# Flamingo block on 8 cores: tokens normalised and the query table scaled on ScalarE, tokens loaded later, values and low score products moved in the first stretch

## The chip, the cores and the metric

The kernel runs on the 8 NeuronCores of one Trainium2 chip. Each core handles 2 of the 16 batch entries and all the weights; the cores exchange nothing. Its time is the device time of one execution, that of the slowest core. Names: TensorE is PE (weight loads PEld), VectorE DVE, ScalarE ACT, GpSimd POOL; SyncE (SP) issues every DMA.

## What is computed

A gated cross-attention block followed by a gated mixture of experts, in fp32:

```python
x = x + tanh(g_xattn) * attention(layernorm(x), ctx_1024, Wq, Wk, Wv, Wo, rel_pos_bias, mask)
x = x + tanh(g_ffn) * moe(layernorm(x), gate_w, w1, b1, w2, b2)

# attention: 16 query heads, 4 key heads, D = 64; 256 tokens attend to 1601 context rows
Q, K, V = split(layernorm(x) @ Wq), split(ctx @ Wk), split(ctx @ Wv)
Q, K = rope(Q), rope(K)
scores = Q @ K.T / 8 + rel_pos_bias[:, |i - j| clipped]
out = softmax(where(mask, scores, -1e9)) @ V @ Wo
# moe: softmax gate over 8 experts, the best 2, gelu between w1 and w2
```

## The kernel before

Each engine has its own program, written out by hand; engines meet at semaphores only, and an engine executes its instructions in the order written. All loads go through SP's one queue.

After the first stretch there are 8 units (2 entries x 4 key heads). Unit u takes 13 steps t of 128 context rows: PE makes the scores in two products ("high" and "low", `scores`), DVE adds the position bias to the first five steps, ACT takes the exponential, PE multiplies by the values, POOL sums. Meanwhile the unit prepares the next one: 32 products of keys and queries (`chunk`) from which DVE takes each row's maximum. That maximum goes by a small DMA (`max_row`) into an extra row of the queries, so that the high score product subtracts it. The first high product of a unit waits for that DMA (`max_in`).

The first stretch does this for unit 0 alone. In its order:

- SP loads the mask, biases, the identity, context part 0 of entry 0 (512 KB), the key weights `wk` (256 KB), the tokens X (256 KB, rows of 512 B), the gates, the rope table for key rounds 0 and 1 (512 KB), context part 1 (288 KB), the table for rounds 2 and 3, and the first half of the query weights `wq` (512 KB). Later it waits for `q_hi` (the queries in fp16) ahead of `queries_first(0)`; behind that wait stand the other copies of keys and queries, the second half of `wq`, `wo`, the bias window of unit 1 (1536 KB), both context parts of entry 1 (800 KB), and last `max_row(0)`.
- Pair 0 of the key heads takes 11 "rope rounds" (`prep_round(0, r)`): PE makes six products of 256 columns in a bank of a ring of three, DVE multiplies them by the rope table (L1062), POOL adds the halves (L449). Rounds 0 to 6 are keys; rounds 7 to 10 are queries, and need the turned tokens and the query table `rq`.
- The tokens: DVE takes their variance ahead of round 0 (`token_variance`), ACT makes 1/std by Ln and Exp (`rstd_of`), DVE normalises after round 0 (`token_norm`, four instructions at L1158), PE turns them after round 3, ACT and DVE split them in high and low halves.
- DVE scales `rq` for both entries by `anyb` (L1299, L1303), and makes the low halves of `wq` (after round 2) and of the value weights `wv` (after round 10; L1040).
- ACT makes fp16 high halves: `context_high`, `weight_high` (L533), `key_high` (L556), a direct copy for the first head (L560), queries (L564, L572).
- PE then makes two of six value rounds (`values`), 32 chunks with the other four value rounds between them, the turn of the maxima, three rope rounds of pair 1 and the low and high products of step 0 (`first_scores`). Its bank ring gives these three rope rounds the banks pa0, pa1, op. Chunks of unit 1 use pa0 and pa1 in turn; a bank is taken again when DVE has multiplied from it.

Of the kernel before, what the change touches and what calls it, by code (L numbers as in the profile page):

```python
# [43 lines left out]
TT = B * QT  # L44
# [39 lines left out]
V_AHEAD, V_FIRST = 2, 6  # L84
# [37 lines left out]
def flamingo_block(nc, x, ctxT, mask, g_x, g_f, wq, wk, wv, wo2, bias_f, bias_far, gateT, w1, b1T, w2, b2,  # L122
# [8 lines left out]
    with ctx:  # L131
        def sb(name, shape, dt=F32):
            return ctx.enter_context(nc.sbuf_tensor(name, shape, dt))
# [37 lines left out]
        rstd = sb("rstd", [128, TT])  # L171
        gates_in = sb("gates_in", [128, 2])
# [58 lines left out]
        def maxima_bank(v, i):  # L231
# [7 lines left out]
            ln_stats ln_mv ln_var ln_log ln_rstd xn_up xt_ps xt_hi xt_lo  # L239
# [14 lines left out]
        def _(sp):  # L254
# [101 lines left out]
            sp.dma_start(ident[:, :], ident_in).then_inc(s["ident_in"], 16)  # L356
            context(0, 0)
            sp.dma_start(wk_f, wk).then_inc(s["wk_in"], 16)
            sp.dma_start(X[:, :, :], x.rearrange("b (q p) d -> p (b q) d", p=128)).then_inc(s["x_in"], 16)
# [3 lines left out]
            context(0, 1)  # L363
            rope_keys(2, 4)
# [165 lines left out]
        def _(act):  # L530
# [18 lines left out]

            def key_high(q, h):  # L550
                k0, n, done = KHALVES[h]
                act.wait_ge(s["rope_add"], ROUNDS * q + done)
                if h == 0 and q:
                    act.wait_ge(s["k1_in"], copied(q))
                    act.wait_ge(s["k2_in"], 64 * q)
                act.activation(khp[:, k0:k0 + n], kr[:, k0:k0 + n], ACT.Copy).then_inc(s["k_hi"], 1)  # L556
# [97 lines left out]
            weight_high(wk_hl[:, 0], wk_f, "wk_in", "wk_hi")  # L654
            act.wait_ge(s["gates_in"], 32)
# [3 lines left out]
            context_high(0, 1)  # L659
# [4 lines left out]
            keys_direct(0)  # L664
            weight_high(wv_hl[:, 0], wv_f, "wv_in", "wv_hi")
# [4 lines left out]
            query_high(0)  # L670
            for v in range(V_FIRST):
                values_out(0, v, ("mp", "op")[v % 2])
# [50 lines left out]
        def _(pe):  # L723
            frees = {}

            def take(bk, *read_out):

                if bk in frees:
                    pe.wait_ge(*frees[bk])
                frees[bk] = read_out  # L730
# [30 lines left out]
            def values(b, v, bk):  # L761

                take(bk, s["v_sb"], VROUNDS * b + v + 1)
                for i, t in enumerate(range(2 * v, min(2 * v + 2, KT))):
                    r, k = rows(t), slice(t * 128, t * 128 + rows(t))
                    last = three(bank[bk][0:r, i * 256:i * 256 + HKV * D], ctx_hl[:, 0, k], ctx_hl[:, 1, k],
                                 wv_hl[:, 0], wv_hl[:, 1])
                last.then_inc(s["v_ps"], 1)
# [184 lines left out]
            pe.wait_ge(s["wv_hi"], 1)  # L953
            pe.wait_ge(s["wv_lo"], 1)
            for v in range(V_AHEAD):
                values(0, v, ("mp", "op")[v % 2])
            pe.wait_ge(s["init_pool"], 2)
            for i in range(PA):
                chunk(0, i)
                if i % 8 == 4 and V_AHEAD + i // 8 < V_FIRST:  # L960
                    values(0, V_AHEAD + i // 8, ("mp", "op")[(V_AHEAD + i // 8) % 2])
            turn_maxima(0)
            for r in range(AHEAD):
                prep_round(1, r, ring[r])
            first_scores(0)
# [65 lines left out]
        def _(dve):  # L1031
# [120 lines left out]
            def token_norm(a, z, n):  # L1152
                dst = xn_first if n == 1 else xn_second
                if n == 3:
                    dve.wait_ge(s["xt_ps"], 2)
                dve.wait_ge(s["ln_rstd"], n)
                for j in range(a, z):
                    last = dve.tensor_scalar(dst[:, j - a, :], X[:, j, :], mv[:, j, 0:1], rstd[:, j:j + 1],  # L1158
                                             ALU.subtract, ALU.mult)
                last.then_inc(s["xn_up"], 1)  # L1160
# [123 lines left out]
            for r in range(KROUNDS):  # L1284
                prep_round(0, r, ring[r % 3])
                if r == 0:
                    token_norm(0, TT, 1)
                    context_low(0, 1)
                if r == 1:
                    dve.wait_ge(s["any_ps"], 1)  # L1290
                    dve.tensor_copy(anyb[:, :], mp[:, 0:B]).then_inc(s["anyb_up"], 1)
                if r == 2:
                    weight_low(wq_hl[:, 1, 0], wq_f[:, 0], wq_hl[:, 0, 0], "wq_hi", "wq_lo")
                if r == 4:
                    turned_low(0, TT * 128, 1)

            dve.wait_ge(s["rq_in"], 16)
            dve.wait_ge(s["anyb_up"], 1)
            dve.tensor_scalar(rq[:, 0], rq_in, anyb[:, 0:1], None, ALU.mult).then_inc(s["rq_up"], 1)  # L1299
            for r in range(KROUNDS, ROUNDS):  # L1300
                prep_round(0, r, ring[r % 3])
            weight_low(wv_hl[:, 1], wv_f, wv_hl[:, 0], "wv_hi", "wv_lo")
            dve.tensor_scalar(rq[:, 1], rq_in, anyb[:, 1:2], None, ALU.mult).then_inc(s["rq_up"], 1)  # L1303
            for i in range(PA):
                chunk(0, i)
            maxima(0)
            maxima_out(0)
            for r in range(AHEAD):
                prep_round(1, r, ring[r])

            dve.wait_ge(s["gates_up"], 1)
            dve.tensor_scalar(gates[:, 0:1], gates[:, 0:1], SUM_UNIT, None, ALU.mult).then_inc(s["gates_up"], 2)
            bias_first(0, 0)
            bias_first(0, 1)
# [122 lines left out]
```

## Time and profile before

| | us |
|---|---|
| median of 3 runs (lowest 419.59, highest 451.07) | 420.41 |
| the profiled execution, its own time | 421.13 |
| its span on the slowest core (core 7); the other cores 413.4 to 418.5 | 419.3 |

| engine | busy us | share of the span |
|---|---|---|
| PE | 382.8 | 91% |
| DVE | 280.9 | 67% |
| POOL | 280.8 | 67% |
| ACT | 195.2 | 47% |

Times in the rows are microseconds from the start of the span, and the rows are of core 7 unless a core is named. Busy shares are averages over the whole span; the change touches its first 60 us only, so those are read instruction by instruction.

### The profile page before, as it was taken

The page shows a single profiled execution, that of the slowest core. Times are in us where ns is not written, and L with a number is a line of the kernel's source. Part 1 is how long each engine was busy: PE and PEld are TensorE (multiplying, and loading weights), DVE is VectorE, ACT ScalarE, POOL GpSimd, SP SyncE. Part 2 cuts the span into 40 slices and gives each one's busy share as a digit, 9 for nine tenths or more (in the row PEclk, how much of TensorE's full clock was granted, in tenths as well). Part 3 has the DMA queues.
Part 4 walks back from the last instruction along what each step waited for, and adds up shares of the span by engine and source line. Part 5 has one row for each costly group of instructions (what it writes and reads, how often), then busy time and mean ns, then how long its engine had stood idle before and what let it go on. Part 6 is the DMA issues. An engine that isn't in the chain of part 4 may idle for free.

```text
span 419.3 us, 5894 instructions; the slowest of 8 cores (413.4 to 419.3 us)
## 1 busy us (share of the span) xinstructions
PE 382.8 (91%) x2016; PEld 175.4 (42%) x2016; DVE 280.9 (67%) x701; ACT 195.2 (47%) x271; POOL 280.8 (67%) x142
## 2 busy tenths in 40 slices
PE   0578879999999999999999999999999979889997
PEld 0354433333334333443442333223233223579996
DVE  6789777877686968386868786774874837523322
ACT  4262333345533543465326343533634576597541
POOL 9174237987999797758777977997799898110000
PEclk9988589999999999999999999999999999999999
DMA  6768900514400360304004506403201010000000
GB/s 154 226 184 201 232 39 2 155 75 116 151 2 1 78 191 0 78 0 152 0 1 91 180 2 175 150 3 114 87 2 50 2 50 2 0 2 2 14 2 13
DMA packets 13525, 31.17 MB, mean 74 GB/s; under 512 B 2052, under 2 KB 3342, under 8 KB 13496
## 3 DMA queue, kind: packets, MB, share of 16 engines
q1 hardware_dynamic: 13496, 30.80, 26.2%
q8 instruction: 16, 0.26, 0.3%
q14 instruction: 13, 0.11, 0.1%
HBM read 22.72 MB, written 0.33 MB: 55 GB/s over the span
## 4 chain that ended last, share of the span: by engine, by line
PE 70%; DVE 11%; ACT 4%; DMA 4%; issue 4%; POOL 4%; SPq 2%; DVEq 0%; POOLq 0%; ACTq 0%
PE op L833 20%; PE pa L784 10%; PE st L808 9%; PE st L813 9%; PE pa L923 6%; PE mp L734 3%; DMA stage<-in_wq 3%; POOL esum L466 2%; PE mp L736 2%; PE mp L849 2%; PE mp L735 2%; DVE junk L1094 2%; DVE pm L1097 2%; PE mp L860 2%; DVE st L1119 2%
## 5 line engine op out<-in xcount | busy, mean ns | idle before, releaser
L466 POOL TENSOR_TENSOR esum<-esum,E 128x1024 f32<-128x1024 f32 (+1 forms) x83 | 195.4, 2354 | 22.8 <-ACT E L595 15.4
L595 ACT ACTIVATE E<-st 128x1024 f32<-128x1024 f32 (+1 forms) x104 | 106.3, 1024 | 161.7 <-PE st L813 92.0
L833 PE MATMUL op<-E,V 128*64 128x512 f32 (+1 forms) x416 | 111.7, 620 | 0.0
L1097 DVE TENSOR_REDUCE pm<-pa 128x1 f32<-128x481 f32 x112 | 70.3, 652 | 17.8 <-PE pa L784 17.6
L808 PE MATMUL st<-Q,K 66*128 66x512 f16 (+1 forms) x208 | 77.3, 382 | 3.2 <-ACT E L595 1.9
L813 PE MATMUL st<-Q,K 128*128 128x512 f16 (+1 forms) x208 | 78.2, 382 | 0.0
L784 PE MATMUL pa<-K,Q 65*128 65x320 f16 x224 | 75.6, 338 | 0.6 <-issue 0.2
L1094 DVE CUSTOM_DVE_ANT_0 junk<-pa,WB 128x320 f32<-128x320 f32 x112 | 54.2, 490 | 19.2 <-PE pa L784 13.8
L1119 DVE SCALAR_TENSOR_TENSOR st<-WB,anyb,st 128x512 f32<-128x512 f32 (+1 forms) x48 | 48.0, 1017 | 16.5 <-PE st L808 15.6
L784 PEld LDWEIGHTS pa<-K,Q 65*128 65x128 f16 x224 | 21.7, 97 | 67.7 <-DVE pm L1094 37.3
L808 PEld LDWEIGHTS st<-Q,K 66*128 66x128 f16 (+1 forms) x208 | 20.6, 99 | 41.8 <-ACT E L595 21.9
L833 PEld LDWEIGHTS op<-E,V 128*64 128x64 f32 (+1 forms) x416 | 21.3, 135 | 31.9 <-issue 27.2
L461 POOL TENSOR_TENSOR esum<-E 128x1024 f32<-128x1024 f32 x8 | 18.9, 2359 | 19.7 <-ACT E L595 19.7
L648 ACT ACTIVATE arena<-st,b_sb 128x256 f32<-128x256 f32 x64 | 25.1, 484 | 14.6 <-PE st L736 14.6
L923 PE MATMUL pa<-arena 128*128 128x128 f32 x256 | 30.9, 275 | 0.0
L813 PEld LDWEIGHTS st<-Q,K 128*128 128x128 f16 (+1 forms) x208 | 20.2, 100 | 24.6 <-issue 5.1
L923 PEld LDWEIGHTS pa<-arena 128*128 128x128 f32 x256 | 29.7, 192 | 0.2
L1261 DVE SCALAR_TENSOR_TENSOR X<-pa,wsel,X 128x128 f32<-128x128 f32 x32 | 9.7, 346 | 25.6 <-PE pa L923 25.6
L449 POOL TENSOR_TENSOR arena<-arena 128x256 f32<-128x256 f32 (+1 forms) x14 | 9.9, 724 | 13.7 <-DVE arena L1062 13.7
L734 PE MATMUL mp<-arena 128*128 128x256 f16 (+2 forms) x56 | 15.2, 278 | 3.7 <-issue 1.7
L734 PE MATMUL st<-xnT,arena 128*128 128x256 f16 x64 | 17.5, 273 | 1.0 <-ACT arena L648 1.0
L473 POOL TENSOR_TENSOR arena<-arena 128x1024 f16<-128x1024 f32 (+1 forms) x8 | 13.8, 1728 | 5.8 <-ACT arena L556 5.8
(158 smaller groups left out, 474.4 us busy)
## 6 DMA issues: line engine op xcount, KB each, us to landing
WB<-bias_rel SPq DMA_DIRECT2D x8, 1536.0 KB, 8.0
K<-arena SPq DMA_DIRECT2D x23, 200.1 KB, 3.9
Q<-arena SPq DMA_DIRECT2D x23, 128.0 KB, 2.4
stage<-in_w SPq DMA_DIRECT2D x4, 512.0 KB, 3.7
arena<-in_w SPq DMA_DIRECT2D x4, 512.0 KB, 6.4
arena<-in_ctxT SPq DMA_DIRECT2D x2, 512.0 KB, 10.2
arena<-in_rope_k SPq DMA_DIRECT2D x2, 512.0 KB, 12.7
stage<-in_wq SPq DMA_DIRECT2D x2, 512.0 KB, 9.7
```

The costliest lines, as they stand in the source:

```text
L466: pool.tensor_tensor(acc[0:r], acc[0:r], E[0:r, n % ERING, :], ALU.add).then_inc(s["sum_up"], 1)
L595: act.activation(E[0:r, n % ERING, :], stp[n % 2][0:r, :], ACT.Exp).then_inc(s["e_up"], 1)
L648: act.activation(hid[n % HBUF][:, c * M:(c + 1) * M], stp[n % 2][:, c * M:(c + 1) * M], ACT.Gelu, bias=b1_sb[:, e * HC + c:e * HC + c + 1] ...
L734: pe.matmul(o, ah, bh, start=True, stop=False)
L784: pe.matmul(bank[bk][:, 0:n], Q1[0:MROW + 1, g, hq * 128:(hq + 1) * 128], K1[0:MROW + 1, g, k0:k0 + n], start=True, stop=True).then_inc(s[ ...
L808: last = pe.matmul(o, K1[0:XROW + 1, g, k], Q1[0:XROW + 1, g, cols], start=first, stop=not first)
L813: last = pe.matmul(o, K2[:, g, k], Q2[:, g, cols], start=first, stop=not first)
L833: last = pe.matmul(op[hf * D:hf * D + D, :], V[0:r, b, t, g * D:(g + 1) * D], E[0:r, n % ERING, hf * 512:hf * 512 + 512], start=(t == 0), ...
L923: last = pe.matmul(bank[bk][:, j * 128:(j + 1) * 128], hid[n % HBUF][:, t], W2[:, w], start=(c == 0), stop=(c == HC - 1))
L1094: dve.tensor_tensor_reduce(junk[:, i % 2, 0:n], src, WB[v % 2][:, j, a:a + n], 1.0, -3.0e38, ALU.add, ALU.max, pm[:, hq, c:c + 1]).then_in ...
L1097: dve.tensor_reduce(pm[:, hq, c:c + 1], src, AX.X, ALU.max).then_inc(s["pa_max"], 1)
L1119: dve.scalar_tensor_tensor(p3, WB[u % 2][:, j0:j0 + nj, t * 128:t * 128 + w], anyb[:, b:b + 1], p3, ALU.mult, ALU.add).then_inc(s["bias_do ...
```

## The change

It edits the first stretch in six places:

- SP: `wk` ahead of context part 0, and X behind context part 1, so also behind the gates and the first rope table.
- ACT normalises the four token tiles as `Identity(rstd * x + shift)`. DVE only makes `shift = -mean * rstd`, after round 0 and the low half of context part 1. On ACT, context part 1 comes ahead of the gates.
- ACT scales the query table: entry 0 after the first half of the keys and its direct copy, entry 1 after the queries.
- DVE makes the low half of `wv` after chunk 3.
- PE makes no value round ahead of the chunks; five stand after chunks 8, 13, 18, 23 and 28, the sixth behind rope round 1 of pair 1.
- The low products of step 0 come ahead of the rope rounds of pair 1; the third of these rounds moves behind the high products, from bank op to bank pa0, and on DVE behind the bias of step 0.

```diff
-V_AHEAD, V_FIRST = 2, 6
+V_CHUNKS, V_FIRST = {8: 0, 13: 1, 18: 2, 23: 3, 28: 4}, 6
@@ sync
+            sp.dma_start(wk_f, wk).then_inc(s["wk_in"], 16)
             context(0, 0)
-            sp.dma_start(wk_f, wk).then_inc(s["wk_in"], 16)
-            sp.dma_start(X[:, :, :], x.rearrange("b (q p) d -> p (b q) d", p=128)).then_inc(s["x_in"], 16)
             for i, g in enumerate((g_x, g_f)):
                 sp.dma_start(gates_in[:, i:i + 1], g.partition_broadcast(128)).then_inc(s["gates_in"], 16)
             rope_keys(0, 2)
             context(0, 1)
+            sp.dma_start(X[:, :, :], x.rearrange("b (q p) d -> p (b q) d", p=128)).then_inc(s["x_in"], 16)
             rope_keys(2, 4)
@@ scalar
+            def query_table(b):
+                act.wait_ge(s["rq_in"], 16)
+                act.wait_ge(s["anyb_up"], 1)
+                act.activation(rq[:, b], rq_in, ACT.Copy, scale=anyb[:, b:b + 1]).then_inc(s["rq_up"], 1)
...
             weight_high(wk_hl[:, 0], wk_f, "wk_in", "wk_hi")
+            context_high(0, 1)
             act.wait_ge(s["gates_in"], 32)
...
             rstd_of(0, TT, 1)
-            context_high(0, 1)
+            act.wait_ge(s["ln_shift"], 1)
+            for j in range(TT):
+                last = act.activation(xn_first[:, j, :], X[:, j, :], ACT.Identity, bias=shift[:, j:j + 1], scale=rstd[:, j:j + 1])
+            last.then_inc(s["xn_up"], 1)
             weight_high(wq_hl[:, 0, 0], wq_f[:, 0], "wq0_in", "wq_hi")
...
             keys_direct(0)
+            query_table(0)
             weight_high(wv_hl[:, 0], wv_f, "wv_in", "wv_hi")
...
             query_high(0)
+            query_table(1)
@@ tensor
+                if b == v == 0:
+                    pe.wait_ge(s["wv_hi"], 1)
+                    pe.wait_ge(s["wv_lo"], 1)
...
-            pe.wait_ge(s["wv_hi"], 1)
-            pe.wait_ge(s["wv_lo"], 1)
-            for v in range(V_AHEAD):
-                values(0, v, ("mp", "op")[v % 2])
...
-                if i % 8 == 4 and V_AHEAD + i // 8 < V_FIRST:
-                    values(0, V_AHEAD + i // 8, ("mp", "op")[(V_AHEAD + i // 8) % 2])
+                if i in V_CHUNKS:
+                    values(0, V_CHUNKS[i], ("mp", "op")[V_CHUNKS[i] % 2])
             turn_maxima(0)
-            for r in range(AHEAD):
-                prep_round(1, r, ring[r])
-            first_scores(0)
+            for hf in range(2):
+                scores(0, 0, hf, 0)
+            prep_round(1, 0, ring[0])
+            prep_round(1, 1, ring[1])
+            values(0, V_FIRST - 1, "op")
+            for hf in range(2):
+                scores(0, 0, hf, 1)
+            prep_round(1, 2, ring[0])
@@ vector
-                    token_norm(0, TT, 1)
                     context_low(0, 1)
+                    dve.wait_ge(s["ln_rstd"], 1)
+                    dve.scalar_tensor_tensor(shift[:, :], mv[:, :, 0], -1.0, rstd[:, :], ALU.mult, ALU.mult)\
+                       .then_inc(s["ln_shift"], 1)
...
-            dve.wait_ge(s["rq_in"], 16)
-            dve.wait_ge(s["anyb_up"], 1)
-            dve.tensor_scalar(rq[:, 0], rq_in, anyb[:, 0:1], None, ALU.mult).then_inc(s["rq_up"], 1)
             for r in range(KROUNDS, ROUNDS):
                 prep_round(0, r, ring[r % 3])
-            weight_low(wv_hl[:, 1], wv_f, wv_hl[:, 0], "wv_hi", "wv_lo")
-            dve.tensor_scalar(rq[:, 1], rq_in, anyb[:, 1:2], None, ALU.mult).then_inc(s["rq_up"], 1)
             for i in range(PA):
                 chunk(0, i)
+                if i == 3:
+                    weight_low(wv_hl[:, 1], wv_f, wv_hl[:, 0], "wv_hi", "wv_lo")
             maxima(0)
             maxima_out(0)
-            for r in range(AHEAD):
-                prep_round(1, r, ring[r])
+            prep_round(1, 0, ring[0])
+            prep_round(1, 1, ring[1])
+            bias_first(0, 0)
+            bias_first(0, 1)
+            prep_round(1, 2, ring[0])
```

## Rows read from the trace of the kernel before

**Rows 1.** Spans and granted TensorE clock of two cores
```profile
core 1: 416.0 us, clock 0.971
core 7: 419.3 us, clock 0.972
```

**Rows 2.** PE's timeline, first high score products, core 1 then core 7: start, duration
```profile
52.13 1.46 PE L808 MATMUL st<-Q,K 66*128 66x512 f16 x3 [2.73 <-DMA Q<-mT]
...
55.61 0.82 PE L808 MATMUL st<-Q,K 66*128 66x512 f16 x3 [1.31 <-DMA Q<-mT]
```

**Rows 3.** The chain of waits, 0 to 130 us: start, duration, what
```profile
50.02 5.55 DMA Q<-mT
...
60.85 0.28 PE mp L734
```

**Rows 4.** SP's timeline: the first copy behind the wait for the queries
```profile
31.64 0.48 SPq L310 DMA_DIRECT2D Q<-arena  x1
```

**Rows 5.** Contexts of entry 1 (L259), then the copy of rows 4: time to landing
```profile
L259 SPq DMA_DIRECT2D arena<-in_ctxT x2: 500/1083/1666, 40.4 to 40.9; - x2
...
DMA to landing us min/median/max: 14.3/14.4/14.5
...
DMA to landing us min/median/max: 2.2/2.2/2.2
```

**Rows 6.** One stretch: busy per engine, granted clock, DMA share, GB/s
```profile
48.00:53.00 5.00, 3.76 (x18) 2.64 (x19) 2.78 (x6) 1.39 (x2) 2.85 (x2) 0.50 0.98 285
```

**Rows 7.** DVE's timeline in the rope rounds: start, duration, line, count
```profile
12.96 0.85 DVE L1145 BATCH_NORM_STATS2 stats<-X 128x6 f32<-128x128 f32 x4
...
14.12 0.17 DVE L1150 TENSOR_SCALAR std<-mv 128x4 f32<-128x4 f32 x1
16.95 0.69 DVE L1062 TENSOR_TENSOR arena<-pa,arena 128x512 f32<-128x512 f32 x1 [2.66 <-DMA arena<-in_rope_k]
17.56 1.56 DVE L1158 TENSOR_SCALAR arena<-X,mv,rstd 128x128 f32<-128x128 f32 x4
19.04 0.75 DVE L1035 TENSOR_TENSOR arena<-arena 128x577 f16<-128x577 f32 x1
...
21.57 1.40 DVE L1040 SCALAR_TENSOR_TENSOR arena<-stage,arena 128x1024 f16<-128x1024 f32 x1 [0.52 <-ACT arena L533]
22.89 1.27 DVE L1062 TENSOR_TENSOR arena<-pa,arena 128x512 f32<-128x512 f32 x2
...
25.48 0.97 DVE L1299 TENSOR_SCALAR arena<-rden,anyb 128x512 f32<-128x512 f32 x1
26.49 0.69 DVE L1062 TENSOR_TENSOR arena<-pa,arena 128x512 f32<-128x512 f32 x1
```

**Rows 8.** ACT's timeline in the same stretch
```profile
17.57 0.69 ACT L541 ACTIVATE arena<-arena 128x577 f16<-128x577 f32 x1 [0.71 <-DMA arena<-in_ctxT]
20.48 1.06 ACT L533 ACTIVATE arena<-stage 128x1024 f16<-128x1024 f32 x1 [2.22 <-DMA stage<-in_wq]
...
26.32 0.40 ACT L533 ACTIVATE arena<-esum 128x256 f16<-128x256 f32 x1
...
30.58 1.04 ACT L572 ACTIVATE arena<-arena 128x1024 f16<-128x1024 f32 x1
```

**Rows 9.** Groups by line: an ACT instruction with a bias per partition
```profile
L648 ACT ACTIVATE arena<-st,b_sb 128x256 f32<-128x256 f32 x64 | 25.1, 484 | 14.6 <-PE st L736 14.6
```

**Rows 10.** DVE's timeline: first chunk of unit 0, then step 0 of unit 0
```profile
32.31 0.49 DVE L1094 CUSTOM_DVE_ANT_0 junk<-st,WB 128x320 f32<-128x320 f32 x1 [1.80 <-issue]
...
57.36 0.48 DVE L1094 CUSTOM_DVE_ANT_0 junk<-pa,WB 128x320 f32<-128x320 f32 x1
...
58.18 1.28 DVE L1119 SCALAR_TENSOR_TENSOR st<-WB,anyb,st 128x1024 f32<-128x1024 f32 x1
```

**Rows 11.** PE's timeline: the low products of step 0
```profile
53.25 1.06 PE L813 MATMUL st<-Q,K 128*128 128x512 f16 x2
```

**Rows 12.** Core 1 in unit 0, one stretch, columns as in rows 6
```profile
56.00:58.00 2.00, 2.00 (x7) 0.61 (x4) 1.56 (x2) 1.07 (x2) 0.00 (x0) 0.50 0.00 0
```

More of the change, by code:

```diff
@@ L171, in flamingo_block @@
         rstd = sb("rstd", [128, TT])
+        shift = sb("shift", [128, TT])
         gates_in = sb("gates_in", [128, 2])
@@ L238, in flamingo_block @@
             ctx_hi ctx_lo wk_hi wk_lo wq_hi wq_lo wq1_up wq1_lo wv_hi wv_lo
-            ln_stats ln_mv ln_var ln_log ln_rstd xn_up xt_ps xt_hi xt_lo
+            ln_stats ln_mv ln_var ln_log ln_rstd ln_shift xn_up xt_ps xt_hi xt_lo
             rope_ps rope_mul rope_two rope_add k_hi direct_up k_lo q_hi q_lo v_ps v_sb
@@ L1152, in token_norm @@
             def token_norm(a, z, n):
-                dst = xn_first if n == 1 else xn_second
                 if n == 3:
@@ L1157, in token_norm @@
                 for j in range(a, z):
-                    last = dve.tensor_scalar(dst[:, j - a, :], X[:, j, :], mv[:, j, 0:1], rstd[:, j:j + 1],
+                    last = dve.tensor_scalar(xn_second[:, j - a, :], X[:, j, :], mv[:, j, 0:1], rstd[:, j:j + 1],
                                              ALU.subtract, ALU.mult)
@@ L1295, in _ @@
                     turned_low(0, TT * 128, 1)
-            dve.wait_ge(s["rq_in"], 16)
-            dve.wait_ge(s["anyb_up"], 1)
-            dve.tensor_scalar(rq[:, 0], rq_in, anyb[:, 0:1], None, ALU.mult).then_inc(s["rq_up"], 1)
             for r in range(KROUNDS, ROUNDS):
                 prep_round(0, r, ring[r % 3])
-            weight_low(wv_hl[:, 1], wv_f, wv_hl[:, 0], "wv_hi", "wv_lo")
-            dve.tensor_scalar(rq[:, 1], rq_in, anyb[:, 1:2], None, ALU.mult).then_inc(s["rq_up"], 1)
             for i in range(PA):
                 chunk(0, i)
+                if i == 3:
+                    weight_low(wv_hl[:, 1], wv_f, wv_hl[:, 0], "wv_hi", "wv_lo")
             maxima(0)
             maxima_out(0)
-            for r in range(AHEAD):
-                prep_round(1, r, ring[r])
+            prep_round(1, 0, ring[0])
[3 more added lines that the diff above has]
+            prep_round(1, 2, ring[0])
             dve.wait_ge(s["gates_up"], 1)
             dve.tensor_scalar(gates[:, 0:1], gates[:, 0:1], SUM_UNIT, None, ALU.mult).then_inc(s["gates_up"], 2)
-            bias_first(0, 0)
-            bias_first(0, 1)
             for u in range(UNITS):
```

## Prediction

> **What bounds the kernel now.** I read the spans first, then PE's timeline for the first high score product of unit 0, because everything in the change lies ahead of it. Core 7 starts that product at 55.61 and ends at 419.3, core 1 starts at 52.13 and ends at 416.0 [rows 1, 2]: 363.7 and 363.9 us remain. The cores differ by when they start unit 0, and hardly by what follows. So the question is when the first high product starts on the slowest core, and what steps 0 and 1 of unit 0 then cost.
>
> The chain of waits says what starts it: a DMA, the row of maxima, issued at 50.02 and 5.55 us under way [rows 3]. It carries 2 KB. The copy at 31.64, issued on an idle queue, landed in 2.2 us [rows 4, 5]; this one took over 5. What stood ahead of it: the second context part of entry 1, issued at 40.9, landed 14.5 us later, at 55.4, and the row of maxima at 50.02 + 5.55 = 55.57 [rows 3, 5]. The DMA engines were 98% busy from 48 to 53 [rows 6]. The row of maxima lands at the end of a backlog, and would have landed then had it been issued three microseconds earlier.
>
> The backlog begins where SP passes its wait for the fp16 queries: ACT makes them from 30.58 to 31.62 [rows 8], SP issues at 31.64 [rows 4], and the backlog is through 55.57 - 31.64 = 23.9 us later. The true chain is therefore rope rounds, fp16 queries, backlog, high products; chunks and maxima run beside the backlog. On core 7 the rope rounds in turn wait for the first rope table at 16.95 (2.66 us idle) and for the high half of `wq`, at 21.57 [rows 7].
>
> **The change, part by part.** The sum is made on core 7 against its own 421.13 us, which is 0.72 above the median of 420.41; I shift it by that at the end.
>
> *Tokens later.* Context part 1 landed at 17.57 [rows 8]. X now takes the last place among the same transfers, so it should land then; the rope table and context part 1 land earlier. But DVE still waits for X and takes the variance ahead of rope round 0. That work lasted from 12.96 to 14.29 [rows 7], so 1.33 us; from 17.57 it ends at 18.90, where round 0 before started at 16.95.
>
> *Normalising on ACT.* After that DVE does round 0 (0.61, from 16.95 to 17.56), the low context half (0.67, from 19.04 to the next start at 19.71, taken at its busy 0.75 less the overlap), and the shift, as small as the variance's last instruction (0.17) [rows 7]: 18.90 + 0.61 + 0.67 + 0.17 = 20.35. Ln and Exp fit beside round 0. Then ACT normalises. No row has this instruction; the nearest are 128x256 without pointer operands at 0.40 [rows 8] and with one at 0.484 [rows 9]. Four of 128 columns cost at least four times 0.25, and at most four times 0.48, unoverlapped: 1.0 to 1.9 us. I take 1.5, near the row with a pointer because these have two. It takes the place of 1.56 us on DVE [rows 7]. ACT is free at 21.9.
>
> The Trainium skill (ScalarE: Activation LUTs, Rules for kernel authors) says to put adds and multiplies on VectorE rather than ScalarE, which speaks against this move. Its section on what a table load costs charges an instruction 186 ns plus 0.833 ns a column plus 93 ns a pointer, with 93 overlapped; as an estimate that is 1.64 us for the four, and the sum would be 0.14 larger. No run here has the instruction yet.
>
> Behind it on ACT stands the high half of `wq`. It started at 20.48, as its DMA landed, and took 1.06 [rows 8]. Now it runs from 21.9 to 22.96, so DVE's low half, and rope round 3 behind it, come 22.97 - 21.57 = **1.4 us later** [rows 7]. Bounds: 0 where X lands 1.4 earlier, by about 16, and 1.8 with the dear normalisation. The earlier rope table gives nothing back, since DVE waits for X in front of it; the 1.56 us that DVE saves go into that wait.
>
> *The query table on ACT.* Before, from round 3 at 22.89 to round 7 at 26.49 there were 3.6 us, 0.97 of them DVE's own scaling [rows 7]. Now DVE reaches round 7 that much earlier, but waits for ACT, whose scaling is queued behind the first half of the keys and its direct copy. Those ended before at 26.32, where the next instruction starts [rows 8]. A scaling of 128x512 lies between 577 columns at 0.69 and 256 at 0.40 [rows 8], with a pointer as in rows 9: 0.5 to 0.75, I take 0.7. So 26.32 + 0.7 = 27.02 against 26.49: **0.55 us later** (0.35 to 0.6). Rounds 7 to 10, POOL's additions and the fp16 copy follow unchanged. The wait of SP passes at 31.64 + 1.4 + 0.55 = 33.6, the backlog is through at 57.5: 1.95 later. Entry 1's table, on ACT behind the queries, is needed only by unit 4, at no cost.
>
> *Values spread, low half of `wv` in the chunks.* DVE loses the second scaling too, 0.97 by the first one's row [rows 7], and PE no longer puts two value rounds ahead of the chunks. With round 7 at 28.45, round 10 ends 1.8 + 0.69 later, near 31.0, and the chunks start there rather than at 32.31 [rows 10]; the low half of `wv`, 0.6 by its size against the 1.40 of rows 7, stands inside. The maxima are issued 0.7 earlier, at 49.3. This is worth nothing while the backlog lasts to 57.5: the cover is 57.5 - 2.2 - 49.3 = 6 us. One value round and the low products move inside the same wait and cost nothing there.
>
> *Third rope round behind the high products.* Before, DVE multiplied it during the wait for the maxima. Now it comes after the bias of step 0, at 57.36, and takes 0.61 as round 0 did; in its bank pa0 the first chunk of unit 1 must wait for it. So PE makes chunks 0 and 1 only after, and DVE, which took them at once from 57.36 on, waits about 0.3 for each before the bias of step 1 at 58.18 [rows 7, 10]. That bias feeds the exponential, the value eviction and PE at 60.85 [rows 3], from where PE stays busy. Price 0.6 + 2 x 0.3 = 1.2 at full clock. At half clock PE takes twice as long for each product: three first products took 1.46 on core 1 and 0.82 on core 7 [rows 2]. The two handovers then cost 1.2, the score products 0.6 more: 2.4. PE waits longer for the maxima than before, so I take the middle, **1.8**. The lower bound is 0.6, the multiply alone.
>
> **Sum.** 1.4 + 0.55 + 1.8 = 3.75 us later: 421.13 + 3.75 = 424.9 for the profiled kind of run, 424.9 - 0.7 = **424.2** against the median. From the bounds, 0 + 0.35 + 0.6 = 0.95 to 1.8 + 0.6 + 2.4 = 4.8: 421.4 to 425.2, and with the 0.72 by which one execution lies above the median, to 425.9.
>
> **Rivals.**
> - *The row of maxima doesn't queue* (faster). If its 2 KB pass the backlog, it lands at 49.3 + 2.2 = 51.5, and PE's work ahead sets the start: the low products ended at 54.31 [rows 11], the same amount of work (a value round for a rope round) starts 0.7 earlier, so 53.6 instead of 55.61. With 1.2 for the third round: 2.0 - 1.2 = 0.8 less, 419.6. For it: chunks do start earlier. Against it: rows 3 and 5. It decides from the point where the landing is under about 4 us after issue. The Trainium skill (DMA: Bandwidth & Descriptors, Queues, rings and completion order) has a DMA's semaphore wait for every earlier write of its DMA engine; by that rule this rival falls, and the 14.5 us of rows 5 agree.
> - *The rope chain isn't late*: X lands early, by 16, or ACT has its work done in DVE's shadow. Then only the third round is left: 420.41 + 1.2 = 421.6. For it: on another core, with less in the way of its DMAs, X may land earlier. Against it: core 7's 17.57, and the slowest core counts.
> - *Half clock through unit 0* (slower). PE now waits some 4 us before the high products; core 1, which had waited 2.73, ran at 0.50, 1.2 GHz, from 56 to 58 [rows 2, 12]. PE-bound work takes double, so a microsecond of it at 0.50 costs half of one. Beyond 2% it needs over 9 us more of it than now: 424.2 + 4.7 = 429. Against it: both cores need 363.7 to 363.9 from there, so it hardly cost core 1 anything.
>
> **How the numbers follow.** Forecast 0.66, no queueing 0.15, chain not late 0.14, half clock 0.05. The range 419.4 to 426.4 takes in the forecast's own range (421.4 to 425.9), the rival at 421.6 and the edge of that at 419.6; left out are the half clock, half of the faster rival and a little of the forecast. Faster or slower by 2%, 8.4 us, is about what a measurement can tell from no change: faster 0.02, same 0.93, slower 0.05 for the half clock.
>
> **What would show it.** Right: DVE idle before the variance until X lands near 17.5; the high half of `wq` starting on ACT behind four normalisations; DVE idle before round 7; the maxima issued earlier and landing later, 7 us or more under way. Wrong: X landing by 16, SP's first query copy at or before 31.6, or the maxima landing within 4 us of their issue.

## The result, and the profile after

| | before | after |
|---|---|---|
| median us | 420.15 | 422.71 |
| ratio to before, 95% interval | | 1.0064, 1.0038 to 1.0091 |
| slowest core of the profiled execution | core 7, 419.3 | core 1, 421.0 |

The change costs 2.7 us by the ratio, 1.6 to 3.8 by its interval. That is within 2%. Before was run again beside it, hence 420.15 where 420.41 stood ahead. The ratios leave out the executions in which the cores of a die ran longer at a lower clock, such as the 451.07 of the first table; the medians keep them.

Because the slowest core changes from one execution to the next, the table that carries the reading is a mean over the eight cores of one profiled execution of each kernel, read from the timelines of SP, DVE and PE. "Rest" is the span less the start of the first high product.

| mean over 8 cores, us | before | after |
|---|---|---|
| SP issues the first query copy | 29.74 | 31.25 |
| DVE starts the first chunk of unit 0 | 29.91 | 29.51 |
| SP issues the row of maxima | 47.63 | 49.64 |
| PE starts the first high product | 52.85 | 54.24 |
| row issued to product started | 5.22 | 4.61 |
| PE idle just ahead of the product | 1.42 | 0.96 |
| rest to the end | 363.57 | 364.77 |
| span | 416.43 | 419.01 |

Of 2.6 us in the mean span, 1.4 have come by the first high product and 1.2 come behind it. The rows are shown on core 1, the slowest. Spans and clocks, to be held against [rows 1]:

```profile
core 1: 421.0 us, clock 0.959
core 3: 415.7 us, clock 0.975
core 6: 416.8 us, clock 0.967
```

SP's timeline: the first query copy and the row of maxima, which answer to [rows 4] and [rows 3].

```profile
33.19 0.48 SPq L311 DMA_DIRECT2D Q<-arena  x1
...
50.84 0.73 SPq L331 DMA_DIRECT2D Q<-mT  x1
```

ACT's timeline ([rows 8]): the four normalisations, the high half of `wq` behind them, entry 0's query table, the fp16 queries.

```profile
20.25 1.66 ACT L668 ACTIVATE arena<-X,shift,rstd 128x128 f32<-128x128 f32 x4 [1.43 <-DVE shift L1304]
21.82 1.04 ACT L534 ACTIVATE arena<-stage 128x1024 f16<-128x1024 f32 x1
...
27.47 0.71 ACT L554 ACTIVATE arena<-rden,anyb 128x512 f32<-128x512 f32 x1
...
32.13 1.04 ACT L578 ACTIVATE arena<-arena 128x1024 f16<-128x1024 f32 x1
```

DVE's timeline ([rows 7, 10]): the statistics of the tokens, the shift, the low half of `wq`, round 7 waiting for the table, the first chunk, the low half of `wv`, then step 0 of unit 0 with the third rope round (57.95) between the bias of step 0 and the chunks of unit 1.

```profile
16.99 0.87 DVE L1161 BATCH_NORM_STATS2 stats<-X 128x6 f32<-128x128 f32 x4 [3.97 <-DMA X<-in_x]
...
19.53 0.69 DVE L1304 SCALAR_TENSOR_TENSOR shift<-mv,rstd 128x4 f32<-128x4 f32 x1
...
22.89 1.22 DVE L1056 SCALAR_TENSOR_TENSOR arena<-stage,arena 128x1024 f16<-128x1024 f32 x1 [1.41 <-ACT arena L534]
...
28.21 0.69 DVE L1078 TENSOR_TENSOR arena<-pa,arena 128x512 f32<-128x512 f32 x1 [1.50 <-ACT arena L554]
...
30.74 0.49 DVE L1110 CUSTOM_DVE_ANT_0 junk<-st,WB 128x320 f32<-128x320 f32 x1
...
32.71 1.43 DVE L1056 SCALAR_TENSOR_TENSOR arena<-esum,arena 128x256 f16<-128x256 f32 x1
...
56.63 1.42 DVE L1135 SCALAR_TENSOR_TENSOR st<-WB,anyb,st 128x512 f32<-128x512 f32 x2 [2.27 <-PE st L823]
57.95 0.68 DVE L1078 TENSOR_TENSOR arena<-pa,arena 128x512 f32<-128x512 f32 x1
59.48 0.49 DVE L1110 CUSTOM_DVE_ANT_0 junk<-pa,WB 128x320 f32<-128x320 f32 x1 [0.78 <-issue]
...
60.55 0.49 DVE L1110 CUSTOM_DVE_ANT_0 junk<-pa,WB 128x320 f32<-128x320 f32 x1 [0.56 <-PE pa L799]
60.96 1.28 DVE L1135 SCALAR_TENSOR_TENSOR st<-WB,anyb,st 128x1024 f32<-128x1024 f32 x1
```

PE's timeline: a chunk held up by the low half of `wv`, a value round's first product, the first high products ([rows 2]), and the first chunk of unit 1.

```profile
34.69 0.43 PE L799 MATMUL st<-K,Q 65*128 65x320 f16 x1 [1.47 <-DVE pm L1110]
34.91 0.42 PE L746 MATMUL mp<-arena 128*128 128x256 f16 x1
...
56.20 0.60 PE L823 MATMUL st<-Q,K 66*128 66x512 f16 x2 [1.69 <-DMA Q<-mT]
...
58.78 0.43 PE L799 MATMUL pa<-K,Q 65*128 65x320 f16 x1 [1.02 <-DVE arena L1078]
```

Four stretches of core 1, with the columns of [rows 6] (length; busy time of PE, its weight loads, DVE, ACT and POOL; granted clock, DMA share, GB/s): chunks, then unit 0.

```profile
38.00:42.00 4.00, 4.00 (x18) 2.20 (x16) 3.62 (x12) 0.60 (x1) 0.00 (x0) 0.50 1.02 224
42.00:46.00 4.00, 4.00 (x16) 1.97 (x15) 3.14 (x9) 1.20 (x2) 0.00 (x0) 0.50 0.99 233
...
58.00:62.00 4.00, 3.22 (x10) 1.59 (x11) 2.65 (x8) 1.02 (x1) 3.44 (x4) 0.50 0.00 0
62.00:66.00 4.00, 4.00 (x17) 1.50 (x16) 3.39 (x6) 1.89 (x3) 2.35 (x1) 0.71 0.00 0
```

What to see: the rope chain is late on this core, as the prediction worked it out for core 7 (X at 16.99, `wq` behind four normalisations, DVE idle 1.50 for the table, the query copy at 33.19). Core 7 itself has X at 15.06 and the copy at 31.25. The chunk stage, from 30.74 to 50.84, lasts 20.1 us, and in the mean of the table 20.1 against 17.7 before. In unit 0 the bias of step 0 ends at 58.05, and that of step 1 begins at 60.96, 2.9 later: the third round and two handovers at a granted clock of 0.50, which is 1.2 GHz.

### The profile page after: what moved, and what is told of

Same layout as the page of the kernel before. It is cut to its first block, busy times and chain, and to the rows that moved or that the text cites. A ratio compares the mean times of both kernels' runs of the same rounds, so it can differ in the third digit from the quotient of the medians.

```text
span 421.0 us, 5896 instructions; the slowest of 8 cores (415.7 to 421.0 us)
## 1 busy us (share of the span) xinstructions
PE 384.7 (91%) x2016; PEld 177.2 (42%) x2016; DVE 278.3 (66%) x696; ACT 198.2 (47%) x277; POOL 279.0 (66%) x142
## 4 chain that ended last, share of the span: by engine, by line
PE 72%; DVE 7%; ACT 5%; issue 2%; DVEq 0%; ACTq 0%
PE op L848 20%; PE pa L799 11%; PE st L823 10%; PE st L828 10%; PE pa L938 6%; PE mp L746 3%; PE mp L864 2%; PE mp L747 2%; PE mp L748 2%; DVE st L1135 2%; PE mp L875 2%; ACT E L601 1%; PE st L746 1%; PE st L748 1%; PE st L747 1%
## 5 line engine op out<-in xcount | busy, mean ns | idle before, releaser
L823 PE MATMUL st<-Q,K 66*128 66x512 f16 (+1 forms) x208 | 78.4, 387 | 2.7 <-DMA Q<-mT 1.7
L828 PE MATMUL st<-Q,K 128*128 128x512 f16 (+1 forms) x208 | 79.3, 388 | 0.0
L746 PE MATMUL pa<-arena 128*128 128x256 f16 (+1 forms) x16 | 5.7, 361 | 14.9 <-DVE arena L1056 13.1
L746 PE MATMUL st<-xnT,arena 128*128 128x256 f16 x64 | 17.5, 273 | 1.0 <-ACT arena L654 1.0
L748 PE MATMUL st<-xnT,arena 128*128 128x256 f16 x64 | 17.4, 273 | 0.0
```

The lines of the kernel that those rows point to most:

```text
L746: pe.matmul(o, ah, bh, start=True, stop=False)
L748: return pe.matmul(o, ah, bl, start=False, stop=True)
L823: last = pe.matmul(o, K1[0:XROW + 1, g, k], Q1[0:XROW + 1, g, cols], start=first, stop=not first)
L828: last = pe.matmul(o, K2[:, g, k], Q2[:, g, cols], start=first, stop=not first)
```

## The experiments

Ratios are to the kernel before, with 95% intervals; 0.1% is 0.42 us. Means are those of the table above, taken in the same way.

**E1, tokens early again (from after).** X goes in front of the gates, and ACT's context part behind the variance.

```diff
             context(0, 0)
+            sp.dma_start(X[:, :, :], ...)
...
             context(0, 1)
-            sp.dma_start(X[:, :, :], ...)
```

> The kernel after, with the tokens loaded where the kernel before loads them, and ACT taking context part 1 behind 1/std as before; all else as after. Theory (DVE's wait for the tokens makes the normalisation, the high half of wq and so the fp16 queries late): SP's first query copy comes about 1.0 us earlier than in the kernel after (mean over the cores 30.2 instead of 31.2), and the time falls by as much, 422.7 to about 421.8. Rival (the four normalisations on ACT are late whatever the load order, as the shift stands behind context part 1 on DVE): first query copy within 0.3 of 31.2, time 422.4 to 422.9.

Measured: 422.97, ratio 1.0055 (1.0036 to 1.0073). X is there at 12.96 for DVE's statistics, not at 14.93 as on after's mean, and the query copy comes at 30.33, 0.92 earlier than in after. The first high product is 0.26 earlier, the rest is 364.76. The copy moved as it should; the time did not follow, within intervals of about 1 us.

**E2, entry 0's query table back on DVE (from after).**

```diff
-            query_table(0)
...
+            dve.tensor_scalar(rq[:, 0], rq_in, anyb[:, 0:1], None, ALU.mult).then_inc(s["rq_up"], 1)
             for r in range(KROUNDS, ROUNDS):
```

> The kernel after, with the query table of entry 0 scaled on DVE where the kernel before has it (entry 1 stays on ACT). Theory: round 7 no longer waits for ACT's queue, 0.97 on DVE against a wait of 1.5: fp16 queries 0.5 earlier, time about 422.2. Rival (the work only changes engines, DVE being as full as ACT there): fp16 queries no earlier or 0.4 later, time 422.7 to 423.1.

Measured: 422.75, 1.0061 (1.0038 to 1.0084); query copy 31.39, so 0.14 later than with the table on ACT. But X came 0.70 later in this execution (15.63 against 14.93 on the mean). Counted from X, the copy follows after 15.76 where after has 16.33, so the table's move to ACT did make it 0.57 later. The time does not show it.

**E3, the third rope round alone (from before).** Low products first, the third round behind the high ones, in PE's order and in DVE's.

```diff
             turn_maxima(0)
-            for r in range(AHEAD):
-                prep_round(1, r, ring[r])
-            first_scores(0)
+            for hf in range(2):
+                scores(0, 0, hf, 0)
+            prep_round(1, 0, ring[0])
+            prep_round(1, 1, ring[1])
+            for hf in range(2):
+                scores(0, 0, hf, 1)
+            prep_round(1, 2, ring[0])
```

> The kernel before, with only this taken from the change: low products of step 0 ahead of the rope rounds of pair 1, the third of these rounds behind the high products, in bank pa0. Theory (its multiply and two late chunks stand on DVE between the bias of step 0 and that of step 1): from the first high product to the end about 1.2 us more than before (mean 363.6 to 364.8), time 420.2 to 421.4. Rival (PE starts the high products one round sooner and unit 0 has slack): no change or 0.5 less, 419.7 to 420.3.

Measured: 422.6, 1.0054 (1.0034 to 1.0074), 2.3 us, more than was expected. The first product comes 0.5 earlier on the mean (52.37), the rest is 365.91, 2.3 longer. DVE's timeline of its slowest core, core 7: the bias of step 0, the third round, two chunks each after a wait, the bias of step 1.

```profile
53.43 1.41 DVE L1123 SCALAR_TENSOR_TENSOR st<-WB,anyb,st 128x512 f32<-128x512 f32 x2 [2.33 <-PE st L808]
55.17 0.69 DVE L1066 TENSOR_TENSOR arena<-pa,arena 128x512 f32<-128x512 f32 x1 [0.33 <-PE pa L736]
56.71 0.49 DVE L1098 CUSTOM_DVE_ANT_0 junk<-pa,WB 128x320 f32<-128x320 f32 x1 [0.79 <-issue]
...
57.77 0.49 DVE L1098 CUSTOM_DVE_ANT_0 junk<-pa,WB 128x320 f32<-128x320 f32 x1 [0.56 <-PE pa L784]
58.19 1.28 DVE L1123 SCALAR_TENSOR_TENSOR st<-WB,anyb,st 128x1024 f32<-128x1024 f32 x1
```

From the end of the first bias, 54.84, to the start of the second 3.35 us pass, where before two chunks stood there, from 57.36 to 58.18, 0.82 [rows 10]. That is 2.5 more at this place, beside 2.3 in time.

**E4, the backlog cut (from before).** The constants and the contexts of entry 1 are issued behind the row of maxima.

```diff
+            bias_window(1)
+            max_row(0)
             for dst, src in (...constants...):
                 sp.dma_start(dst, src).then_inc(s["const_in"], 16)
-            bias_window(1)
             context(1, 0)
             context(1, 1)
-            max_row(0)
```

> The kernel before, with SP issuing the constants (wo, gate, b1, b2) and both context parts of entry 1 behind the row of maxima of unit 0 rather than ahead of it; all else as before. Theory (the row of maxima lands when the transfers ahead of it are through): it lands 2 to 3.5 us after its issue instead of 4.3 to 5.9, PE's idle time ahead of the first high product (mean 1.3 over the cores) goes, and PE's own work ahead of it becomes the bound: time 420.2 to about 418.9. Rival (a 2 KB row doesn't queue, its 5 us are latency): it lands as late as before, time 420.2.

Measured: 418.1, 0.9937 (0.9911 to 0.9962), 2.6 us faster. SP's timeline of core 2, then PE's:

```profile
49.02 0.73 SPq L330 DMA_DIRECT2D Q<-mT  x1
...
51.60 0.80 SPq L259 DMA_DIRECT2D arena<-in_ctxT  x2
```

```profile
52.59 0.81 PE L808 MATMUL st<-Q,K 66*128 66x512 f16 x3
```

Row issued to product is 3.39 on the mean instead of 5.22, and PE idles ahead of it on no core. The row did wait for the transfers in front of it. PE's own work, rope rounds and low products, now ends last.

**E5, the third round ahead again (from after),** in PE's order and DVE's, in bank `mp`.

```diff
             values(0, V_FIRST - 1, "op")
+            prep_round(1, 2, "mp")
             for hf in range(2):
                 scores(0, 0, hf, 1)
-            prep_round(1, 2, ring[0])
```

> The kernel after, with the third rope round of pair 1 ahead of the high products again (bank mp instead of op, which the sixth value round has there), on PE and on DVE; all else as after. Theory A (the forecast's sum: the late fp16 queries cost as well as the third round): what follows the first high product goes back from 364.8 to about 363.6, the first high product stays at 54.2 or comes a little later (PE has one round more ahead of it): 421.4 to 422.0. Theory B (the third round is all of it, as it alone gave 2.4 on the kernel before, and the late queries cost nothing): 420.2 to 420.6.

Measured: 421.65, 1.0029 (1.0012 to 1.0046), so 1.5 us under after by the ratios and 1.1 by the medians. This is what theory A expected, and the interval of the difference is about 1.3 either way. The rest falls from 364.77 to 362.95, and the first product comes 1.1 later (55.33).

**E6, the change with the backlog cut,** E4's edit on after.

```diff
+            max_row(0)
             for dst, src in (...constants...):
...
             context(1, 1)
-            max_row(0)
```

> The kernel after, with the constants and both context parts of entry 1 issued behind the row of maxima of unit 0, as in the cut of the kernel before. Theory (the fp16 queries no longer count, the end of the chunks does; in the kernel after the maxima were issued at 49.6 on average, in the cut kernel before at 48.6): first high product 3.3 us after the issue, 52.9, and 364 from there: about 420.4, so over 2 us slower than the cut kernel before. Rival (with the backlog gone the change's earlier chunks come out): maxima issued at 47.5 or earlier, time 417.5 or less, faster than the cut kernel before.

Measured: 420.93, 1.0011 (0.9999 to 1.0024). By the ratios it gains 2.2 on after, but stays 3.1 behind E4: the first product at 52.98 is 1.0 later than E4's (51.99) and the rest 0.6 longer. With PE idle ahead of the product on no core, the maxima are still issued 0.8 later than in E4 (49.42 against 48.60).

**E7, E4's edit on E3,** the same lines moved.

```diff
+            max_row(0)
...
             context(1, 1)
-            max_row(0)
```

> The kernel before with the backlog cut and the third rope round behind the high products. Theory (PE's work ahead of the high products is now the bound, so PE gains a round, 1.28 at half clock, and DVE loses about 1.2 at full clock behind it): within 0.5 of the cut kernel alone, 417.7 to 418.6. Rival (the third round costs 2.4 wherever it stands behind the high products): 419.5 or more.

Measured: 419.31, 0.998 (0.9962 to 0.9998), 1.8 above E4 by the ratios and between the two expectations. PE's start gains 1.3 on E4 (50.72), the rest loses 1.5 (364.77). With the wait gone the third round is still dearer behind the products than ahead of them.

**E8, two rope rounds among the chunks (from E4).** PE makes them while DVE reduces chunks.

```diff
+                if i in (16, 24):
+                    prep_round(1, i // 8 - 2, ring[i // 8 - 2])
             turn_maxima(0)
-            for r in range(AHEAD):
-                prep_round(1, r, ring[r])
+            prep_round(1, 2, ring[2])
             first_scores(0)
```

> The kernel before with the backlog cut, and PE making the first two rope rounds of pair 1 behind chunks 16 and 24 (banks pa0 and pa1, DVE multiplying them behind the maxima as before). Theory (PE's work ahead of the high products is the bound in the cut kernel, and PE has room between the chunks): PE's work behind the maxima falls by 2.56 at half clock, the landing of the row, 2.2 to 2.6 us after issue, becomes the bound: first high product about 0.9 earlier than in the cut kernel, 417.2. Rival (PE is as full as DVE in the chunks at half clock): maxima issued 0.5 to 1.5 later, time 418 to 419.

Measured: 417.71, 0.9942 (0.992 to 0.9964). Like E4, from which it cannot be told apart in time, it lies below both kernels, 0.6% under before. The stage did not grow by the twelve products of these two rounds: from first chunk to the maxima it took 17.67 on the mean, 17.92 in E4, at a mean granted clock of 0.86 against 0.63. The first product comes at 49.73 on the mean, 2.3 earlier than in E4, yet the rest is 364.22, 1.0 longer. It splits by core. PE's first high products on core 2, which was to last 415.6, then on core 1, which lasted 410.2:

```profile
49.73 1.46 PE L808 MATMUL st<-Q,K 66*128 66x512 f16 x3 [1.13 <-DMA Q<-mT]
```

```profile
47.91 1.23 PE L808 MATMUL st<-Q,K 66*128 66x512 f16 x3 [0.16 <-DMA Q<-mT]
```

The stretches behind them, core 2, then core 1 (last three columns: granted clock, DMA share, GB/s):

```profile
50.00:54.00 4.00, 4.00 (x13) 1.89 (x12) 3.06 (x7) 1.02 (x1) 1.17 (x2) 0.50 0.81 261
54.00:58.00 4.00, 4.00 (x17) 1.38 (x16) 3.40 (x6) 1.64 (x3) 2.28 (x1) 0.73 0.20 70
```

```profile
50.00:54.00 4.00, 2.49 (x16) 1.14 (x14) 4.00 (x8) 2.32 (x3) 0.79 (x1) 1.00 0.74 190
54.00:58.00 4.00, 4.00 (x22) 1.48 (x20) 3.54 (x9) 1.03 (x1) 3.86 (x2) 1.00 0.09 35
```

Cores 1 and 5, which idled 0.16 at most, need 362.3 from the product on; the six that idled 1.13 to 1.19 need 363.7 to 365.9. Core 1 had 0.50 from 46 to 48 and is at 1.00, 2.4 GHz, from 50 on; core 2 had 1.00 from 44 to 48 and works at 0.50, 1.2 GHz, from 50 to 54. So they differ in the clock ahead of the product as well as in idling.

**E9, the tokens' part alone (from before):** SP's order, the shift, four normalisations on ACT.

```diff
-                    token_norm(0, TT, 1)
                     context_low(0, 1)
+                    dve.scalar_tensor_tensor(shift[:, :], mv[:, :, 0], -1.0, rstd[:, :], ...)
...
+                last = act.activation(xn_first[:, j, :], X[:, j, :], ACT.Identity, bias=shift[:, j:j + 1], scale=rstd[:, j:j + 1])
```

> The kernel before, with only the tokens' part of the change: wk ahead of context part 0, X behind context part 1, DVE making the shift and ACT the four normalisations, context part 1 ahead of the gates on ACT. Theory (late fp16 queries reach the first high product through the backlog): first query copy 1.0 us later than in the kernel before (30.7 instead of 29.7), first high product and time 0.7 to 1.0 later: 421.1. Rival (the backlog's length varies more than the query copy moves, and swallows it): first high product within 0.3 of 52.9, time 420.2.

Measured: 420.41, 1.0005 (0.9981 to 1.0028). Query copy 31.21 (1.5 later), first product 53.81 (0.96 later), rest 362.78 (0.8 shorter): the product moved as the theory had it, the time as the rival had it. SP and PE on core 7:

```profile
32.02 0.48 SPq L311 DMA_DIRECT2D Q<-arena  x1
```

```profile
54.58 0.82 PE L813 MATMUL st<-Q,K 66*128 66x512 f16 x3 [0.31 <-DMA Q<-mT]
```

**E10, the values' part alone (from before):** six value rounds among the chunks, none ahead of them, and the low half of `wv` inside.

```diff
+V_CHUNKS, V_FIRST = {5: 0, 10: 1, 15: 2, 20: 3, 25: 4, 30: 5}, 6
...
                 chunk(0, i)
+                if i == 3:
+                    weight_low(wv_hl[:, 1], wv_f, wv_hl[:, 0], "wv_hi", "wv_lo")
```

> The kernel before, with all six value rounds of entry 0 between the chunks (after chunks 5, 10, 15, 20, 25 and 30) instead of two ahead of them, and DVE making the low half of wv after chunk 3, as in the change. Theory (chunks start earlier, but DVE's low half and PE at half clock make them longer, and the row of maxima lands behind the backlog anyway): first chunk about 1.0 earlier, maxima issued 0.5 to 2 later than in the kernel before, first high product and time within 0.5 of it: 420.2 to 420.7. Rival (the chunks bound the stretch): time follows the chunks' start, 419.2.

Measured: 421.4, 1.0029 (1.0002 to 1.0056), 1.2 us by the ratio, above both expectations. DVE's first chunk is 1.3 earlier (28.57) and the maxima are issued 1.9 later (49.57): the stage lasts 21.0 instead of 17.7. Its slowest core, 2, with DVE's low half of `wv` and two of the stage's stretches:

```profile
32.62 1.93 DVE L1039 SCALAR_TENSOR_TENSOR arena<-esum,arena 128x256 f16<-128x256 f32 x1
```

```profile
37.00:41.00 4.00, 4.00 (x16) 1.89 (x15) 3.59 (x13) 0.60 (x1) 0.00 (x0) 0.50 0.91 154
41.00:45.00 4.00, 4.00 (x18) 2.41 (x17) 3.55 (x11) 0.60 (x1) 0.00 (x0) 0.50 1.00 212
```

PE is busy throughout these two, at half clock. On this core the maxima are issued at 53.18, and the high product follows at 56.87. The mean span of this one execution, 415.9, lies under before's 416.4. Over all twelve executions the mean of the cores is 417.6, against 416.2 over the 25 of before beside them that the ratio counts: the loss is not that of one core, and this profile shows little of it.

**E11, one rope round among the chunks (from E4),** two behind.

```diff
+                if i == 24:
+                    prep_round(1, 0, ring[0])
             turn_maxima(0)
+            prep_round(1, 1, ring[1])
             prep_round(1, 2, ring[2])
```

> The cut kernel before, with one rope round of pair 1 (not two) made by PE behind chunk 24. Theory (with two rounds moved PE stood idle 1.1 us and unit 0 began at half clock on six of eight cores, 364.2 from there against 362.3 on the two that did not idle): PE works through to the high products, first product 2.4 to 2.8 after the issue of the maxima instead of 1.9, but full clock behind it, 363.2: 417.0 to 417.4, as fast or faster than with two rounds. Rival (the clock costs nothing here): 0.6 slower than with two rounds, 418.2.

Measured: 419.35, 0.9976 (0.9958 to 0.9994), 1.6 above E4 by the ratios and above both expectations. PE idles on no core, the first product is at 51.37, 0.6 earlier than E4's, and the rest is 363.77, 0.5 longer. A PE that never idles there is not enough. The two profiled executions hardly differ (mean span 415.1, E4 415.3; slowest core 417.4, E4 417.1); over all executions that the ratios count, the mean of the cores is 415.2 against 414.6 and the median of the slowest core 417.6 against 416.0. Behind the product the cores split by clock though none had idled. Core 3, whose product starts at 51.70, needs 363.1 to the end, core 6, at 50.20, 365.6:

```profile
52.00:56.00 4.00, 3.10 (x17) 1.34 (x15) 4.00 (x10) 1.42 (x2) 0.93 (x2) 1.00 0.89 210
```

```profile
52.00:56.00 4.00, 4.00 (x12) 1.72 (x11) 3.08 (x7) 2.00 (x3) 0.00 (x0) 0.50 0.75 192
```

**E12, the query tables on ACT (from E9).**

```diff
+            query_table(0)
             weight_high(wv_hl[:, 0], wv_f, "wv_in", "wv_hi")
...
-            dve.tensor_scalar(rq[:, 0], rq_in, anyb[:, 0:1], None, ALU.mult).then_inc(s["rq_up"], 1)
```

> The kernel after, with both its PE reorderings put back: two value rounds ahead of the chunks and the low half of wv ahead of them, the three rope rounds of pair 1 and then low and high products of step 0. What is left of the change is tokens and query table on ACT and the order of loads. Theory (third round and values are the whole loss; late fp16 queries move the first high product, but PE then idles less ahead of it and starts unit 0 at full clock): first high product about 1.0 later than in the kernel before, 0.8 less from there, time 420.2 to 420.8. Rival (the late queries do cost, and were hidden in the run with the tokens alone by chance): 421.5 or more.

Measured: 420.82, 1.0022 (1.0 to 1.0044), at the upper edge of the theory. Query copy 31.83, first product 54.50 (1.65 later than before's), rest 362.36 (1.2 shorter).

## Why the forecast came out as it did

422.7 lies 1.5 under the forecast and inside its range, and the sum of 3.75 lies within the interval of 1.6 to 3.8. The terms do not hold the shares they were given, so that the total came out near is luck in part.

*Backlog.* It holds. In E4 the row lands in time once the constants and contexts stand behind it, in E8 the product starts 1.84 to 1.89 after the row's issue on every core, and the rival in which it doesn't queue falls. By the Trainium skill (DMA: Bandwidth & Descriptors, Queues, rings and completion order) a DMA's semaphore waits for earlier writes of its engine; E4 agrees, with 5.22 going to 3.39 and PE no longer waiting. But the sign "7 us or more under way" failed: the row was issued 2.0 later, not earlier, and from issue to product it took 3.8 to 6.2.

*Late fp16 queries, 1.95.* The steps were right on core 1: X at 16.99 against 17.57 worked out, the four normalisations 1.57 from start to start against 1.5, the copy at 33.19 against 33.6. The estimate from the Trainium skill (ScalarE: Activation LUTs, what a table load costs) was 1.64, and the row has 1.66 whole.

Two signs that the prediction had set for being wrong did appear on most cores: X was there by 16 on six, the copy went out by 31.6 on five, core 7 among both, where the prediction had made core 7's 17.57 count for all; the mean copy is 1.5 late. The table's 0.55 holds: counted from X, the copy is 0.57 later with the table on ACT, in E2 against after (15.76, 16.33) and in E9 against E12 (15.83, 16.40). From the copy to the first high product 23.1 us pass in before, 23.0 in after, 22.6 in E9 and 22.7 in E12, so most of the lateness reaches the product.

What failed is the step from the product to the end, where a late start was charged in full: late queries alone delayed the first high product by 0.96 (E9) and the time by 0.2 (-0.8 to 1.2), with the tables by 1.65 and 0.9 (0 to 1.8, E12); taking 0.9 of lateness out of after's copy moved the product by 0.26 and the time by nothing that shows (E1). So 1.95 was charged where the runs give 0.2 to 0.9.

*Values and the low half of `wv`, "worth nothing, cost nothing".* This failed with its sign. The maxima should have been issued 0.7 earlier; they came 2.0 later on the mean. The low half, 0.6 by size though before's trace had it at 0.75 on core 7, took 0.88 to 1.61 on the eight cores of after (0.97 to 1.95 in E10), and PE stood 1.47 for it at 34.69. The value round that went from ahead of the chunks to among them is six products, 0.21 each at 1.2 GHz, 1.3. Together 2.7, about the 2.4 that the stage grew, but no run has either alone. All six kernels with the low half inside have a long stage, 19.6 to 21.0 on the mean; E8, with twelve products more and the low half outside, does not, and E11, with six more, takes 18.5. So the low half and PE's wait for it are the likelier cause, and the price of a value round is an estimate.

The prediction took the chunk stage for DVE's with room on PE; at half clock PE is busy all of 38 to 46. Before's core 1, whose chunks run from 28.56 to 46.24, shows the room there was:

```profile
34.00:38.00 4.00, 3.69 (x12) 1.35 (x12) 4.00 (x13) 0.60 (x1) 0.00 (x0) 0.56 1.07 247
38.00:42.00 4.00, 3.99 (x15) 1.59 (x13) 3.68 (x12) 0.60 (x1) 0.00 (x0) 0.50 1.01 229
42.00:46.00 4.00, 2.58 (x11) 1.27 (x10) 3.09 (x10) 2.60 (x3) 0.28 (x1) 0.50 1.07 233
```

On the mean the clock falls sooner in after: 4 to 6 us into the chunks it is 0.50, in before 0.93. That alone does not make the stage long, for E9 has 0.59 there and a stage of 18.0. The cover of 6 us was there for an earlier row, not for one 2 us later: on two cores of after PE no longer waits for it. E10 alone costs 1.2 (0.1 to 2.4). E6 stays 3.1 behind E4 where no backlog covers anything, though it carries the other parts too.

*Third round behind the high products, 1.8.* Mechanism and place are right: the multiply at 57.95, PE's first chunk of unit 1 held 1.02 by it, and DVE waiting for two chunks. Alone it costs 2.3 (1.4 to 3.1, E3), taken out of after it gives back 1.5 (E5). The reason for the middle between 1.2 and 2.4 did not come: PE waited less, 0.96 against 1.42. Nor does the price double at half clock when the cores of all kernels are sorted by the clock granted in the 4 us from the first product. Over the eight kernels with the round ahead, cores at 0.90 or more need 362.9 for the rest (42 cores), those below 0.60 need 364.6 (12); over the six with it behind, 364.2 (21) and 365.6 (12). By this the round costs 1.3 at the higher clock and 1.0 at the lower; E4 and E6, at 1.00 there on every core, differ by 0.6. The kernels differ in other things too, so this is an estimate. Run alone, the round is the largest part of the loss.

*The sum.* Alone the parts give 0.9 + 1.2 + 2.3 = 4.4 (E12, E10, E3), together 2.7. The 1.7 between is within what these four intervals allow together, about 2, so no overlap of the parts is shown. At the first product there is none: 1.65 later, 0.26 later and 0.49 earlier make 1.4, and after has 1.4. An oversized first term stood in for the missing loss of the second: 1.95 and nothing were forecast, about 0.9 and 1.2 came.

*Half clock.* The rival at 429 did not come. In the small it was there: 0.50 on core 1 from 58 to 62.

*Open.* What shortens the rest when the first product comes later (E5, E9, E10, E12: 362.4 to 363.0 against 363.57) was seen, not tried. It goes with the clock granted in the 4 us from the product, on the mean 0.91 to 1.00 in these four and 0.75 in before. It does not go with idling: in E7 and E11 no core idled, the clock is 0.88 and 0.82, and the rest is 364.8 (third round behind) and 363.8. No run set the clock by itself, and what a kernel must do to have 1.00 there stays open.

## What to carry to other kernels

Before work is moved "under" a stage, the engine that hides it is to be read at the clock it had in that stage, stretch by stretch: at 1.2 GHz PE of core 1 was busy throughout from 38 to 46, while E8, at a mean of 0.86, took two rope rounds among the chunks without a longer stage. Work taken out of a wait does not become free; put behind the awaited product it stood in front of the next consumer and cost 1.5 to 2.3 us, while issuing the unhurried transfers later took the wait away and 2.6 us with it (E4). And a total near the forecast does not vouch for its terms: only the runs with one part alone showed one term at half its size or less and another that had been put at nothing.

## What was not expected of the hardware

The same fp32 instruction of 128x256 (low half of `wv`) took 0.75 or 0.76 us on seven cores of before, 0.47 on the eighth, and 0.41 to 2.14 in its new place over the six kernels that have it there (0.88 to 1.61 in after). On core 1 of after POOL adds beside it:

```profile
31.74 3.54 POOL L474 TENSOR_TENSOR arena<-arena 128x1024 f16<-128x1024 f32 x2
```

POOL adds beside it on every core of before too, so that alone does not sort these times. The shift, 128x4, took 0.68 or 0.69 on all cores of after where the prediction had 0.17, each time with one of POOL's additions running. In E1 it took 0.15 or 0.16 on the five cores where none ran. After's core 1 (its shift, 19.53 to 20.22, stands above), then the shift on E1's core 0, where POOL works until 16.25 and again from 17.76:

```profile
19.10 1.10 POOL L450 TENSOR_TENSOR arena<-arena 128x256 f32<-128x256 f32 x1 [8.99 <-DVE arena L1078]
```

```profile
16.93 0.15 DVE L1304 SCALAR_TENSOR_TENSOR shift<-mv,rstd 128x4 f32<-128x4 f32 x1
```

On all eight cores of after the shift ends 0.01 to 0.03 behind the end of that addition, as if it had to wait for it. No run varied POOL's work by itself. And with the same program on both, core 2 of E8, which idled one microsecond more than core 1 ahead of the high products, was at half clock from 50 to 54 and needed 3.6 us more to the end; E11's core 6 had half clock there without any idling.
